# Gate and up sums from seven block products of whole numbers, and D times x added by VectorE

## The diff under test

Gate and up sums of hidden tiles 0 to 3 are made as before (8 tile-halves). For 30 pairs of tiles a step makes the gate sums (even steps) or the up sums (odd steps) of two hidden tiles over all 1,024 tokens: the weights of the pair are four blocks (feature half by hidden tile), the x of two feature halves and two token halves four more, and seven products of 8 matmuls replace eight. The x sums are made once, the weight sums each step (three by VectorE, one 2,048-wide operation for two by GpSimd), the products are added up by VectorE in float32. `xqT` holds whole numbers now; the dequantization factor multiplies the gate sums (`dve_gd`, `dve_gd_pair`) and, for up, the result of the down projection. p of 14 pairs goes to DRAM and comes back for the down projection, which no longer waits for the last product p at its start. In the mixer the diagonal matmul is gone, VectorE adds D times x, and its order within a tile is changed.

```diff
+    A11, A12, A21, A22 = (AR3[:, i * 4096:(i + 1) * 4096] for i in range(4))
+    A12m22, A21p22, A11p22 = (AR2[:, i * 4096:(i + 1) * 4096] for i in range(3))
+    A11p12, A21m11 = A12, A21
...
+    raw = [[AR5[:, i * 4096 + j * 2048: i * 4096 + (j + 1) * 2048] for j in range(2)] for i in range(3)]
+    bsum = [AR4[:, i * 5120:(i + 1) * 5120] for i in range(2)]
+    acc = [cv(AR4, 20480, 2 * T, F32), cv(AR6, 0, 2 * T, F32)]
+    sg2 = cv(AR4, 28672, 2 * T, BF16)
+    FIRST, NPAIR = 2, 32
+    NS = 2 * (NPAIR - FIRST)
+    BANKS = (1, 5, 6, 7, 2, 3, 0, 4)
...
+    ADDS = (((0, 1), 1, 0, 1), ((0, 0), 2, 0, -1), ((1, 0), 2, 1, 1), ((1, 1), 1, 1, -1),
+            ((0, 0), 4, None, 1), ((1, 1), 4, None, 1), ((0, 0), 5, None, 1), ((1, 1), 6, None, 1))
+    LAST_USE = (None, 3, 2, None, 5, 6, 7)
+    copies = [cv(AR6, 8192 + i * 2048, 512, F32) for i in range(2)]
+
+    def bank_of(s, i):
+
+        return pb[BANKS[(7 * s + i) % 8]]
...
-        t.wait_ge(dg_rd.h, dg_rd.at(oc))
+        t.wait_ge(xp_rd.h, xp_rd.at(NOC + oc))
         t.wait_ge(sbf.h, sbf.at(oc))
         for j in range(2):
             t.wait_ge(mm_rd.h, mm_rd.at((oc, j)))
             t.wait_ge(ce_rd.h, ce_rd.at((oc, j)))
         for half in range(2):
-            t.matmul(pb[4 + half][:, :], diag[oc % 2][:], hs_v[oc % 2][:, half * 512:(half + 1) * 512],
-                     start=True, stop=False)
-            for k in range(4):
-                c = half * 4 + k
-                for j in range(2):
+            for j in range(2):
+                for k in range(4):
+                    c = half * 4 + k
                     o = pb[4 + half][j * 64:(j + 1) * 64, k * 128:(k + 1) * 128]
                     t.matmul(o, Xp[oc % 2][:, c * 128 + j * 64: c * 128 + j * 64 + 64],
-                             E_v[j][:, c * 128:(c + 1) * 128], start=False, stop=False)
+                             E_v[j][:, c * 128:(c + 1) * 128], start=(k == 0), stop=False)
...
+    def free_bank(t, seq):
+        s, i = divmod(seq, 7)
+        if i in (0, 3):
+            t.wait_ge(cpd.h, cpd.at((s, i // 3)))
+        else:
+            t.wait_ge(adv.h, adv.at((s, LAST_USE[i])))
+
+    def pe_products(t, s):
+
+        r, b = raw[s % 3], bsum[s % 2]
+        prods = ((b[:, 1024:2048], A22), (r[0][:, 0:1024], A21p22), (r[1][:, 1024:2048], A11p12),
+                 (b[:, 0:1024], A11), (b[:, 2048:3072], A11p22), (b[:, 4096:5120], A12m22),
+                 (b[:, 3072:4096], A21m11))
+        for i, (w, x) in enumerate(prods):
+            if i == 0:
+                t.wait_ge(rsg.h, rsg.at(s))
+                t.wait_ge(bsd.h, bsd.at(s))
+            elif i == 5:
+                t.wait_ge(bsp.h, bsp.at(s))
+            if s == 0 and i in (1, 2, 4, 5, 6):
+                t.wait_ge(asm.h, asm.at({1: "21+22", 2: "11+12", 4: "11+22", 5: "12-22", 6: "21-11"}[i]))
+            seq = 7 * s + i
+            if seq < 8:
+                t.wait_ge(pml.h, pml.at(4 + seq // 2))
+            else:
+                free_bank(t, seq - 8)
+            for kc in range(8):
+                mm = t.matmul(bank_of(s, i)[:, :], w[:, kc * 128:(kc + 1) * 128], x[:, kc * 512:(kc + 1) * 512],
+                              start=(kc == 0), stop=(kc == 7))
+            mm.then_inc(mfd.h, mfd.up((s, i)))
...
+        for s in range(NS):
+            pe_products(t, s)
...
+                    elif grps[0] == 0:
+                        seq = max(q for q in range(7 * NS - 8, 7 * NS) if BANKS[q % 8] == tt)
+                        free_bank(t, seq)
+                    elif og == 0 and tt == 0 and grps[0] > 1:
+                        t.wait_ge(p_ld[grps[0] - 2].h, p_ld[grps[0] - 2].at("all"))
+                        t.wait_ge(ppr.h, ppr.at(NPAIR - 1))
...
+            v.scalar_tensor_tensor(yd[:, b], hs_v[oc % 2][:, b], dcol[:, oc:oc + 1], pb[4 + half][:, :],
+                                   ALU.mult, ALU.add).then_inc(ydr.h, ydr.up((oc, half)))
...
-            v.tensor_mul(yg[:, b], pb[4 + half][:, :], g_v[oc % 2][:, b]).then_inc(ygr.h, ygr.up((oc, half)))
+            v.tensor_mul(yg[:, b], yd[:, b], g_v[oc % 2][:, b]).then_inc(ygr.h, ygr.up((oc, half)))
+
+    def dve_yn(v, oc):
...
+            if oc > 0:
+                dve_y(v, oc - 1)
             dve_xw(v, NOC + oc)
             if oc > 0:
-                dve_y(v, oc - 1)
+                dve_yn(v, oc - 1)
...
-        v.tensor_scalar(xq_of(tt)[:], qf[:], C_MAGIC, lst[:, c + 19: c + 20], ALU.subtract,
-                        ALU.mult).then_inc(xq_rd.h, xq_rd.up(tt))
+        v.tensor_scalar(xq_of(tt)[:], qf[:], C_MAGIC, None, ALU.subtract).then_inc(xq_rd.h, xq_rd.up(tt))
...
+    def dve_gd(v, m):
+
+        hc, jg = SEQ[m]
+        v.wait_ge(guf.h, guf.at(m))
+        v.wait_ge(deq_ld[jg].h, deq_ld[jg].at(0))
+        if m == 0:
+            v.wait_ge(r1_st[0].h, r1_st[0].at(3))
+        elif m > 1:
+            v.wait_ge(slu.h, slu.at(m - 2))
+        v.tensor_mul(gdb[m % 2][:], pb[GB[pair_of(m)]][:, :],
+                     deq_row[:, jg * 512:(jg + 1) * 512]).then_inc(gdr.h, gdr.up(m))
...
+    def dve_wsum(v, s):
+
+        r, b = raw[s % 3], bsum[s % 2]
+        v.wait_ge(rsg.h, rsg.at(s))
+        if s < 2:
+            v.wait_ge(r1_st[1].h, r1_st[1].at(NTT - 1))
+        else:
+            v.wait_ge(mfd.h, mfd.at((s - 2, 6)))
+        v.tensor_sub(b[:, 0:1024], r[1][:, 0:1024], r[1][:, 1024:2048])
+        v.tensor_sub(b[:, 1024:2048], r[0][:, 1024:2048], r[0][:, 0:1024])
+        v.tensor_add(b[:, 2048:3072], r[0][:, 0:1024], r[1][:, 1024:2048]).then_inc(bsd.h, bsd.up(s))
+
+    def dve_adds(v, s, which):
+        a4 = acc[s % 2].rearrange("p (n h t) -> p n h t", n=2, h=2)
+        for j in which:
+            (n, h), i, other, sign = ADDS[j]
+            o = a4[:, n, h, :]
+            v.wait_ge(mfd.h, mfd.at((s, i)))
+            if j == 0 and s == 0:
+                v.wait_ge(r1_st[1].h, r1_st[1].at(NTT - 1))
+            elif j == 0 and s == 1:
+                v.wait_ge(xq_rd.h, xq_rd.at(NTT - 1))
+            elif j == 0 and s % 2 == 0:
+                v.wait_ge(slp.h, slp.at(s // 2 - 1))
+            elif j == 0:
+                v.wait_ge(ppr.h, ppr.at(FIRST + s // 2 - 1))
+            if other is None:
+                v.wait_ge(adv.h, adv.at((s, {4: 1, 5: 3, 6: 4, 7: 5}[j])))
+                v.tensor_add(o, o, bank_of(s, i)[:, :]).then_inc(adv.h, adv.up((s, j)))
+            else:
+                v.wait_ge(cpd.h, cpd.at((s, other)))
+                v.tensor_tensor(o, copies[other][:], bank_of(s, i)[:, :],
+                                ALU.add if sign > 0 else ALU.subtract).then_inc(adv.h, adv.up((s, j)))
+
+    def dve_gd_pair(v, k):
+        i = k - FIRST
+        v.wait_ge(adv.h, adv.at((2 * i, 7)))
+        a3 = acc[0].rearrange("p (n t) -> p n t", n=2)
+        v.tensor_mul(a3, a3, deq_row.unsqueeze(1).to_broadcast([128, 2, T])).then_inc(gdq.h, gdq.up(i))
+
+    def dve_p_pair(v, k):
+        i = k - FIRST
+        v.wait_ge(adv.h, adv.at((2 * i + 1, 7)))
+        v.wait_ge(slp.h, slp.at(i))
+        if k >= 18:
+            v.wait_ge(p_st[k % 2].h, p_st[k % 2].at(k - 2))
+        v.tensor_mul(p_pair(k), acc[1][:], sg2[:]).then_inc(ppr.h, ppr.up(k))
 
     def dve_ffn(v):
-        for n in range(1, 128):
-            dve_p(v, n)
+        dve_p(v, 1)
+        for m in (2, 3):
+            dve_gd(v, m)
+            dve_p(v, m)
+        dve_asum(v, "12-22", A12m22, A12, A22, ALU.subtract)
+        dve_gd(v, 4)
+        dve_asum(v, "11+12", A11p12, A11, A12, ALU.add)
+        dve_p(v, 4)
+        dve_asum(v, "21+22", A21p22, A21, A22, ALU.add)
+        dve_gd(v, 5)
+        dve_asum(v, "11+22", A11p22, A11, A22, ALU.add)
+        dve_p(v, 5)
+        dve_gd(v, 6)
+        dve_wsum(v, 0)
+        dve_p(v, 6)
+        dve_gd(v, 7)
+        dve_asum(v, "21-11", A21m11, A21, A11, ALU.subtract)
+        dve_p(v, 7)
+        for s in range(NS):
+            dve_adds(v, s, range(4))
+            if s + 1 < NS:
+                dve_wsum(v, s + 1)
+            dve_adds(v, s, range(4, 8))
+            if s % 2 == 0:
+                dve_gd_pair(v, FIRST + s // 2)
+            else:
+                dve_p_pair(v, FIRST + s // 2)
...
-                v.tensor_add(zst[k % 2][:], pb[tt][:, :], r1b[k % 4][:]).then_inc(zev.h, zev.up((og, tt)))
+                v.scalar_tensor_tensor(zst[k % 2][:], pb[tt][:, :], lst[:, tt * 20 + 19: tt * 20 + 20], r1b[k % 4][:],
+                                       ALU.mult, ALU.add).then_inc(zev.h, zev.up((og, tt)))
...
+    def act_sign_raw(s, i):
+        s.wait_ge(rw_ld[i % 3].h, rw_ld[i % 3].at(i))
+        s.sign(raw[i % 3][0][:], raw[i % 3][0][:])
+        s.sign(raw[i % 3][1][:], raw[i % 3][1][:]).then_inc(rsg.h, rsg.up(i))
+
+    def act_copy(s, i, j):
+        s.wait_ge(mfd.h, mfd.at((i, 3 * j)))
+        if i > 0:
+            s.wait_ge(adv.h, adv.at((i - 1, 1 + 2 * j)))
+        else:
+            s.wait_ge(xqf.h, xqf.at((7, 1)))
```

(194 more changed lines are left out.)

43 lines of the change are left out of this document (21 added, 22 removed).

## What the kernel has to compute

```python
# mixer: proj = x @ in_proj_w.T; conv of 4 taps and silu; scan over the tokens
y = jnp.moveaxis(ys, 0, 1) + D[None, None, :, None] * hs
y = y * jax.nn.silu(gate)
y = y * jax.lax.rsqrt(var + EPS) * norm_weight        # then y @ out_proj_w.T
# feed-forward part, D = 2048, H = 8192
def activation_quant(x):
    s = 127.0 / jnp.max(jnp.abs(x), axis=-1, keepdims=True)
    return jnp.clip(jnp.round(s * x), -128, 127) / s
def ternary_matmul(x, w):
    return jnp.matmul(x, jnp.sign(w).T)
xq = activation_quant(rms_norm(x))
g = jax.nn.silu(ternary_matmul(xq, W_g))
u = ternary_matmul(xq, W_u)
return ternary_matmul(g * u, W_d)
```

## Where the time went without the edit

| what | value |
|---|---|
| time, median of 3 | 2481.46 us |
| profiled execution's own time | 2480.82 us |
| its span, slowest core | 2478.8 us (2471.8 to 2478.8) |
| granted TensorE clock, by core | 0.993 to 0.995 |
| TensorE matmul busy | 2398.3 us (97%), x13120 |
| VectorE / ScalarE / GpSimd busy | 888.7 (36%) / 1095.3 (44%) / 211.4 us (9%) |
| chain that ended last | PE 88%, DVE 5%, issue 3%, ACT 2%, DMA 1% |
| DMA | 281.60 MB, mean 114 GB/s |

### Its profile

How to read it: one execution, slowest core, us unless ns; L and a number is a source line. 1 busy time by engine, 2 the same in 40 slices (tenths; PEclk the granted TensorE clock), 3 DMA queues, 4 the chain that set the end, 5 groups by cost and what they waited for, 6 DMA issues and landing times.

```text
span 2478.8 us, 35545 instructions; the slowest of 8 cores (2471.8 to 2478.8 us)
## 1 busy us (share of the span) xinstructions
PE 2398.3 (97%) x13120; PEld 1127.1 (45%) x13120; DVE 888.7 (36%) x1527; ACT 1095.3 (44%) x1512; POOL 211.4 (9%) x433
## 2 busy tenths in 40 slices
PE   4999999999999999998999999999999999999998
PEld 1455544444444444444444444444444444444443
DVE  1656667877877843374111111111111100101104
ACT  1445458888888840027333333333333333223220
POOL 1000011111111110000000000000000010100000
PEclk9999999999999999999999999999999999999999
DMA  9723467878877788435444434343434365656557
GB/s 152 116 51 70 80 124 154 164 161 154 166 152 158 165 177 168 79 82 144 73 80 72 82 70 83 71 83 70 84 68 85 68 107 97 143 86 145 106 99 254
DMA packets 93976, 281.60 MB, mean 114 GB/s; under 512 B 10864, under 2 KB 19312, under 8 KB 91760
## 3 DMA queue, kind: packets, MB, share of 16 engines
q0 software_dynamic: 51024, 177.56, 42.0%
q1 hardware_dynamic: 42784, 101.79, 15.4%
HBM read 431.28 MB, written 25.56 MB: 184 GB/s over the span
## 4 chain that ended last, share of the span: by engine, by line
PE 88%; DVE 5%; issue 3%; ACT 2%; DMA 1%; DVEq 0%; POOL 0%; ACTq 0%; POOLq 0%
PE pb L292 21%; PE pb L617 18%; PE pb L639 18%; PE pb L616 18%; PE pb L543 8%; DVE AR L766 2%; DVE AR L806 2%; DMA XT<-x_prev 1%; PE pb L410 1%; DVE AR L655 1%; PE pb L463 1%; PE pb L335 1%; PE pb L457 1%; PE pb L465 1%; PE pb L421 0%
## 5 line engine op out<-in xcount | busy, mean ns | idle before, releaser
L616 PE MATMUL pb<-AR 128*128 128x512 bf16 x1984 | 753.7, 380 | 3.0 <-ACT AR L1160 3.0
L617 PE MATMUL pb<-AR 128*128 128x512 bf16 x1984 | 754.1, 380 | 0.0
L292 PE MATMUL pb<-AR 128*128 128x512 bf16 x2048 | 458.4, 380 | 0.0
L1203 ACT ACTIVATE AR<-pb 128x512 bf16<-128x512 f32 x128 | 76.4, 597 | 571.6 <-PE pb L617 571.5
L616 PEld LDWEIGHTS pb<-AR 128*128 128x128 bf16 x1984 | 193.8, 98 | 238.5 <-issue 4.6
L617 PEld LDWEIGHTS pb<-AR 128*128 128x128 bf16 x1984 | 194.3, 98 | 234.2 <-issue 1.1
L292 PEld LDWEIGHTS pb<-AR 128*128 128x128 bf16 x2048 | 195.4, 98 | 220.6 <-issue 1.4
L655 DVE SCALAR_TENSOR_TENSOR AR<-AR,convw_sb 128x1024 f32<-128x1024 bf16 x192 | 246.6, 1284 | 104.4 <-ACT AR L1000 91.0
L1197 ACT ACTIVATE AR<-AR 128x2048 bf16<-128x2048 bf16 x64 | 121.8, 1909 | 258.4 <-DMA AR<-wd 258.4
L292 PE MATMUL pb<-XT,AR 128*128 128x512 bf16 x1024 | 228.4, 382 | 0.0
L639 PE MATMUL pb<-AR,XT 128*128 128x512 bf16 x1024 | 223.4, 381 | 3.8 <-ACT AR L1197 3.8
(11 more groups left out here) (164 smaller groups left out, 1882.7 us busy)
## 6 DMA issues: line engine op xcount, KB each, us to landing
AR<-whs POOLq DMA_DIRECT2D x64, 512.0 KB, 6.7
AR<-ab_dram SPq DMA_DIRECT2D x64, 512.0 KB, 5.4
AR<-wd POOLq DMA_DIRECT2D x64, 512.0 KB, 11.8
AR<-wg POOLq DMA_DIRECT2D x62, 512.0 KB, 5.8
AR<-wu POOLq DMA_DIRECT2D x62, 512.0 KB, 7.8
AR<-wgt POOLq DMA_DIRECT2D x32, 512.0 KB, 5.3
AR<-ea_dram SPq DMA_DIRECT2D x64, 256.0 KB, 5.7
AR<-wop POOLq DMA_DIRECT2D x32, 512.0 KB, 9.4
```

Of the source, the lines that this page charges most:

```text
L292: mm = t.matmul(pb[bank][:, :], w[:, kc * 128:(kc + 1) * 128], x[:, kc * T + half * 512: kc * T + (half + 1) * 512], start=(kc == 0), stop ...
L616: t.matmul(gb[:, :], wg3[:, kc, :], xqT[jg][:, kc, :], start=(kc == 0), stop=(kc == NKC - 1))
L617: mm = t.matmul(ub[:, :], wu3[:, kc, :], xqT[jg][:, kc, :], start=(kc == 0), stop=(kc == NKC - 1))
L1203: s.activation(sgev[m % 4][:], pb[GB[pair_of(m)]][:, :], AF.Silu).then_inc(slu.h, slu.up(m))
```

## A guess before measuring

TensorE was taken to bound both changed stages: 2481.5 - 103.8 (fewer matmuls) + 21 (steps) - 10 (attention half) + 5 (FFN start) = about 2394 us, range 2372 to 2430.

## Measured

Faster: a run takes 1.6% less time than it did.

| | before | after |
|---|---|---|
| time, median of 4 | 2481.53 us | 2444.81 us |
| ratio, 95% interval | | 0.9844, [0.9825, 0.9864] |
| profiled execution: own time / span | 2480.82 / 2478.8 us | 2439.15 / 2437.4 us |
| granted clock by core | 0.993 to 0.995 | 0.979 to 0.983 |
| TensorE matmul busy | 2398.3 us, x13120 | 2283.7 us, x12576 |

What follows compares the result with a forecast made beforehand.

Steps and rivals of the forecast that it cites:

- Where the FFN begins: At the start of the feed-forward part, dequantization and x sums come before work TensorE needs: 5 us lost.
- 480 fewer matmuls: Gate/up products: 3,360 matmuls instead of 3,840 at 0.216 us each, removing 103.8 us if TensorE stays the limit.
- 21 us allowed: Gate/up steps: odd-step silu before a ScalarE copy can push the chain past 12.1 us; 0.35 us a step allowed.
- its rival: Gate/up steps: GpSimd's weight sum blocks VectorE, 14.6 us a step, 150 us back, about 2532 us; slower overall had 0.05.
- "At most" 2.8 us: Gate/up steps: one VectorE 2,048-wide product for gate or p takes at most 4 x 0.692 us.
- the 10.4 counted: VectorE's work in a gate/up step: additions 5.5, bf16 additions 2.1, products 2.8, together 10.4 us.
- the 12.1 that a step has: Gate/up steps: TensorE's 56 matmuls at 0.216 us, the time in which the other engines must finish.
- the 9.7 that growth in proportion gave: Gate/up steps: GpSimd's 2,048-wide weight sum at 9.7 us, scaled from 607 ns for 128 columns.
- Mixer: 10 us forecast: Attention half: 64 matmuls go, at most 13.8 us; VectorE gains two 0.7 us operations per channel tile; 10 us saved.
- VectorE's slack: Attention half: VectorE waited 78.3 us for transposes over 27 tiles, 2.9 us each, against two added 0.7 us operations per tile.

## Looking back

### Why the prediction was wrong

The forecast was 2394 us, range 2372 to 2430, and 94% for faster; measured were 2444.81 us. Faster was right, the size was not: the kernel gained 37 us of the 87. Without the stores named next it took 2373.41 us, just inside the range and 21 us below the forecast, whose other terms were off too, most of them to the safe side.

**The main cause: eight stores of 512 bytes, at 71 us.** The dequantization factors lie in one column of SBUF, 4 bytes in each of 128 partitions, and are stored to DRAM to be loaded back as a row. With these stores left out, and another row loaded in place of theirs, the changed kernel took 2373.41 us; added alone to the kernel before, with nobody to load them, they made it 82 us slower, 2563.9 us. While they ran, the DMA engines were busy all the time at 59 GB/s, other stores of 1 MB landed after 43.5 us instead of 6.1, and weights after up to 86.9. ScalarE stood before the signs of those weights, its copies of transposed x stood behind the signs in its program, and TensorE waited 49.7 and 24.8 us; without the stores these two waits were 4.4 and 5.6 us in all.

**The step that failed** is the forecast's "Where the FFN begins, dequantization and x sums come before work that TensorE needs: 5 us lost". It counted engine work and had no term for the stores, which are 4 KB in all. The changed profiled execution is 41.4 us shorter. The mixer gave 21.0 us of that, 480 fewer matmuls 103.8 and the down projection 2.4; the steps took 12.7 back (739.1 against 726.4 us). What is left over, 73.1 us, was lost between the output projection and the first of the new products, where 5 were forecast. The stores account for 70.6 of it (377.3 us to the first product, 306.7 without them), and the other 2.5 us are within the 5.

**Why so dear.** The same 1,024 writes of 4 bytes each, 512 or 64 bytes apart, cost nothing measurable: 2369.4 and 2366.1 us, the same number of packets, 3.0 to 4.8 us to landing instead of 37.9 (in the kernel before). So small writes cost this much when they lie side by side in DRAM, 4 bytes from one to the next, and not at 64 bytes; where between the two it begins, and what inside (the DMA engines, the memory) does it, isn't shown. The Trainium skill, "DMA: Bandwidth & Descriptors", section "Specifications", has it that below 512 bytes a transfer is a read-modify-write and not at line rate. That fits the direction, but by size alone the spread stores would be as slow, and the runs say they aren't.

**480 fewer matmuls, 103.8 us:** right. With GpSimd's sum of weights cut from 2,048 to 128 columns, the 3,360 matmuls took 726.9 us, 0.216 us each.

**Steps: 21 us allowed, 12.7 measured.** The forecast laid this to the silu that stands before ScalarE's second copy in odd steps, and it named as its rival that GpSimd's weight sum keeps VectorE out of products with both inputs in SBUF. 29 of the 60 steps began with a wait, each behind an odd one, where the silu is; with GpSimd's sum cut to 128 columns the silu stood where it was and all 29 waits were gone. So the silu by itself costs nothing here, and the waits came when the blocking was added to it (a kernel with the blocking and no silu was not run). The 21 us were put down to the silu alone, and that they came near the 12.7 is luck. "At most" 2.8 us for a 2,048-wide product of VectorE did not hold either: it took 5.02 us for gate and 4.2 for p beside GpSimd's sum, 2.29 with the sum cut. VectorE was busy 11.3 us a step (680 us over the 60), not the 10.4 counted, of the 12.1 that a step has. But GpSimd's sum took 4.07 us, not the 9.7 that growth in proportion gave, so the blocking ended within VectorE's spare time in even steps and little beyond it in odd ones, and the rival's 2532 us stayed far off. (That price doesn't follow from the forecast's own terms: 150 us for the steps and the other terms as they stand make about 2523.) The Trainium skill, "SBUF — State Buffer", section "Who interferes with whom", says that a VectorE instruction with two SBUF inputs contends with a GpSimd one that reads SBUF, and that this contention is an exclusive lock. The trace agrees: the gate product ended 2.16 us after GpSimd's end, close to the 2.29 it takes alone.

**Mixer: 10 us forecast, 20 measured.** That part alone on the kernel before took 2461.49 us. The forecast counted the 64 matmuls (13.8 us) and a loss; it missed that TensorE's bank comes free with the D x addition and no longer with the product by the gate behind it, 0.37 us in each of 31 tiles. It read this dependency as the 5.6 us of waits of TensorE for VectorE in the profile, 0.2 us a tile, but the stretch around such a wait was 0.37 us longer. VectorE's slack held, as forecast.

### What to carry to other kernels

Count small writes by where they land, not by their bytes: a column of 4-byte values stored side by side to DRAM cost 71 to 82 us in 8 stores, and nothing measurable when each value had its own 64 bytes; look for a DMA share near 1 with few GB/s. Such stores delayed the other stores and the weight loads of the next stage, so price them by what waits for those. Where GpSimd takes over a part of VectorE's work, price VectorE's operations with two SBUF inputs as waiting for GpSimd's whole instruction, and put that against the slack of the chain, not against busy time.

### What the runs showed of the hardware

- 4-byte writes side by side into 512 bytes of DRAM: median 37.9 us to landing of 128 of them; 4.8 us at a distance of 512 bytes, 3.0 us at 64 bytes, on 8 cores at once.
- GpSimd's 2,048-column bf16 sum took 4.07 us, while a 128-column one took 0.42 us: less than in proportion.
- A VectorE product of two SBUF inputs, 2,048 float32 columns, took 2.29 us beside the small sum and 5.02 us on average when it met GpSimd's 2,048-column one; VectorE's 512-column additions with one input in PSUM took 0.68 us in both.
- In 40 us without a matmul TensorE's granted clock was 0.53 on average; in the 10 us before, while it still multiplied, it was 1.00.
